# Order of the list and table loads, a split clear, and chunk-wise selection matrices in a three-round graph kernel

**Profiler page.** One profiled execution on the slowest core, in us unless ns is written; L12 is line 12 of the kernel. 1 busy time (PEld: TensorE's weight loads), 2 busy tenths in 40 slices (PEclk: granted clock), 3 DMA queues, 4 the chain that ended last, 5 costly groups with the idle time before them and its releaser, 6 DMA issues.

```text
span 7142.9 us, 47895 instructions
## 1 busy us (share of the span) xinstructions
PE 2668.2 (37%) x11399; PEld 2514.1 (35%) x11399; DVE 1326.7 (19%) x4643; ACT 435.3 (6%) x1186; POOL 4493.7 (63%) x4697
## 2 busy tenths in 40 slices
PE   1545444444444442333323233323333333333323
PEld 0434344343443433333323233323333333333333
DVE  4322222222222221111111111111111111111101
ACT  3201000000000000000000000000000000000000
POOL 3656656656566556666666666665666666666665
PEclk6767767776776765555555555555555555555555
DMA  4111111212111111111111111111111111111111
GB/s 121 53 56 58 59 55 59 59 55 59 55 58 58 56 52 49 51 51 51 51 51 51 50 51 52 50 52 45 53 50 52 50 52 51 51 51 50 52 49 48
DMA packets 282513, 389.05 MB, mean 54 GB/s; under 512 B 86987, under 2 KB 194904, under 8 KB 282472
## 3 DMA queue, kind: packets, MB, share of 16 engines
q0 software_dynamic: 150048, 307.60, 15.1%
q1 hardware_dynamic: 126044, 77.79, 3.6%
q10 hardware_dynamic: 6380, 3.20, 0.2%
HBM read 336.91 MB, written 51.34 MB: 54 GB/s over the span
## 4 chain that ended last, share of the span: by engine, by line
another core or an unknown queue 60%; issue 18%; PE 9%; DVE 7%; DVEq 5%; ACT 1%; POOL 0%; DMA 0%; ACTq 0%; SPq 0%; POOLq 0%
PE bank L723 4%; PE bank L695 3%; DVE win L968 2%; DVE acc L906 2%; DVEq L898 1%; DVEq L968 1%; DVEq L906 1%; PE bank L649 0%; DVE stats L792 0%; ACT acc L421 0%; POOL rows L348 0%; PE bank L630 0%; DVEq L161 0%; DVE acc L920 0%
## 5 line engine op out<-in xcount | busy, mean ns | idle before, releaser
L348 POOL DMA_INDIRECT rows<-table,idx x4625 | 4430.6, 958 | 2594.3 <-issue 1438.5
L723 PE MATMUL bank<-win,rows 128*128 128x48 f32 x6252 | 1448.0, 374 | 2775.5 <-issue 2711.9
L723 PEld LDWEIGHTS bank<-win,rows 128*128 128x128 f32 x6252 | 1471.6, 321 | 2770.6 <-issue 2702.7
L906 DVE TENSOR_TENSOR acc<-acc,bank 128x48 f32 x1173 | 237.5, 202 | 5199.5 <-remote 4561.0
L695 PE MATMUL bank<-win,rows 128*128 128x192 f32 x3126 | 709.8, 381 | 606.5 <-DVE win L968 336.6
L695 PEld LDWEIGHTS bank<-win,rows 128*128 128x128 f32 x3126 | 629.1, 228 | 637.4 <-DVE win L968 363.2
L968 DVE TENSOR_SCALAR win<-iota,key,sw_col 128x192 f32<-128x192 f32 x1563 | 506.8, 387 | 35.8 <-issue 34.7
L637 PE MATMUL bank<-ident,h_rows 128*128 128x128 f32 x98 | 37.7, 385 | 709.5 <-issue 619.2
L637 PEld LDWEIGHTS bank<-ident,h_rows 128*128 128x128 f32 x98 | 16.4, 167 | 742.2 <-issue 717.2
L630 PE MATMUL bank<-sums,W1s 128*128 128x192 f32 (+1 forms) x784 | 233.4, 465 | 16.1 <-ACT sums L501 8.1
L630 PEld LDWEIGHTS bank<-sums,W1s 128*128 128x128 f32 x784 | 195.8, 279 | 34.6 <-ACT sums L501 19.7
(11 more groups left out here) (100 smaller groups left out, 1033.2 us busy)
## 6 DMA issues: line engine op xcount, KB each, us to landing
rows<-table,idx POOLq DMA_INDIRECT x4625
table<-st SPq DMA_DIRECT2D x98, 256.0 KB
table<-st SPq DMA_DIRECT2D x98, 64.0 KB
x<-st SPq DMA_DIRECT2D x98, 64.0 KB
x_rows<-x SPq DMA_DIRECT2D x98, 64.0 KB
x_rows<-in_x_dram SPq DMA_DIRECT2D x97, 64.0 KB
h_rows<-table SPq DMA_DIRECT2D x97, 64.0 KB
out_dram<-st SPq DMA_DIRECT2D x97, 64.0 KB
```

Of the source, the lines that this page charges most:

```text
L348: eng.indirect_dma_start(out=rows[:, slot, :], out_offset=None, in_=table[:, :], in_offset=bass.IndirectOffsetOnAxis(ap=idx[:, slot:slot + ...
L723: ins = eng.matmul(agg_ps[v][:, q * W:(q + 1) * W], rows[:, slot, :], window[:, slot, :], start=(k == 0), stop=(k == n - 1))
L906: eng.tensor_tensor(a, a, sums_ps, ALU.add).then_inc(s_acc, 1)
```

**Old kernel.**

- median of 3 runs: 7139.45 us (7136.97 to 7146.33)
- the profiled execution's own time: 7144.77 us
- its span: 7142.9 us
- busy: POOL, PE, PEld, DVE, ACT: 63%, 37%, 35%, 19%, 6%
- granted TensorE clock, mean: 0.575 of full speed

**Computes.**

```python
ew = (weight - weight.min()) / (weight.max() - weight.min() + 1e-8)
def rgcn(h, W, root, b):                       # W: [4, 128, 128]
    m = sum((etype == r)[:, None] * (h[src] @ W[r]) for r in range(4)) * ew[:, None]
    return segment_sum(m, dst, 12500) + h @ root + b
h = relu(layernorm(x))
x = x + rgcn(relu(rgcn(h, W1, root1, b1)), W2, root2, b2)
h = relu(layernorm(x))
out = x + segment_sum(weight[:, None] * h[src], dst, 12500) @ W3.T + b3
```

**Modification.** The list loads move from ScalarE's queue to SyncE's (SP), between the sixth and the seventh block of x. Six blocks instead of two (`EARLY`) have their statistics taken ahead of the lists. The semaphore for the stored table is split in two: the first five blocks, and the rest. ScalarE clears the columns of the first five blocks after the lists and before the remaining blocks; VectorE clears the rest inside round one, at unit 1, ahead of the first add. In rounds two and three the selection matrices, made so far for 16 chunks by one compare and one multiply (two tensor_tensor), are made by one fused tensor_scalar for each chunk, spread over three places between the adds.

```diff
-EARLY = 2
+EARLY = 6
@@ SyncE
-            for b in range(NB):
+            def load_block(b):
                 for lo, hi, n in block_parts(b):
                     eng.dma_start(...).then_inc(s_x[b], 16)
+            for b in range(EARLY):
+                load_block(b)
+            for a, arr in ((0, etype), (1, src), (2, dst), (3, weight)):
+                ...
+            for b in range(EARLY, NB):
+                load_block(b)
@@ ScalarE
-            for a, arr in ((0, etype), (1, src), (2, dst), (3, weight)):
-                ...
             copy_lists(0)
             copy_lists(3)
+            eng.wait_ge(s_tabled[0], TABLED[0])
+            eng.memzero(acc[:, 0:ZB * BT * P]).then_inc(s_zero, 1)
             for b in range(EARLY - 1, NB):
                 table_rows(b)
-            eng.wait_ge(s_tabled, TABLED)
-            eng.memzero(acc[:, 0:ACC // 2]).then_inc(s_zero, 1)
@@ VectorE
-            eng.wait_ge(s_tabled, TABLED)
-            eng.memset(acc[:, ACC // 2:ACC], 0.0).then_inc(s_zero, 1)
+            def clear_rest():
+                eng.wait_ge(s_tabled[1], TABLED[1])
+                eng.memset(acc[:, ZB * BT * P:ACC], 0.0).then_inc(s_zero, 1)
@@ first_round
-                eng.wait_ge(s_zero, 2)
                 def adds(u, v, w):
                     base = bases(u, w)
+                    if first(u, 1):
+                        clear_rest()
+                        eng.wait_ge(s_zero, 2)
@@ fast(r), rounds two and three
-                def compare(c, v, n):
-                    eng.tensor_tensor(window[:, v * UC:v * UC + n, :], iota[:, 0:W].unsqueeze(1).to_broadcast([P, n, W]),
-                                      rel[:, bass.ds(c, n)].unsqueeze(2).to_broadcast([P, n, W]), ALU.is_equal).then_inc(s_eq, 1)
-                def weigh(c, v, n, u):
-                    eng.wait_ge(s_eq, u + ((r - 1) * NU + 1))
-                    slots = window[:, v * UC:v * UC + n, :]
-                    eng.tensor_tensor(slots, slots, wt[:, bass.ds(c, n)].unsqueeze(2).to_broadcast([P, n, W]),
-                                      ALU.mult).then_inc(s_window, 1)
+                def weigh(c, v, lo, hi, last):
+                    for k in range(lo, hi):
+                        ins = eng.tensor_scalar(window[:, v * UC + k, :], iota[:, 0:W], rel[:, bass.ds(c + k, 1)],
+                                                wt[:, bass.ds(c + k, 1)], ALU.is_equal, ALU.mult)
+                    if last:
+                        ins.then_inc(s_window, 1)
@@ unit of fast(r), after the add of group q
-                        if ahead and q == 1:
-                            compare(c, v, n)
-                        if ahead and q == 2:
-                            weigh(c, v, n, u + RING)
+                        if ahead and q > 0:
+                            weigh(c, v, (q - 1) * n // 3, q * n // 3, q == UG - 1)
```

More of the change, by code:

```diff
@@ L135, in build @@
         s_hold = sem("s_hold")
-        s_idx, s_eq, s_window = sem("s_idx"), sem("s_eq"), sem("s_window")
+        s_idx, s_window = sem("s_idx"), sem("s_window")
         s_row = [sem(f"s_row{k}") for k in range(NSLOT)]
@@ L149, in build @@
         s_hload = [sem(f"s_hload{k}") for k in range(XR)]
-        s_x, s_tabled = [sem(f"s_x{b}") for b in range(NB)], sem("s_tabled")
+        s_x, s_tabled = [sem(f"s_x{b}") for b in range(NB)], [sem("s_tabled_a"), sem("s_tabled_b")]
         s_stored = [sem("s_stored0"), sem("s_stored1")]
@@ L235, in block_parts @@
             return [(0, BT - 1, P), (BT - 1, BT, last_rows)]
-        TABLED = 16 * sum(len(block_parts(b)) for b in range(NB))
+        ZB = EARLY - 1
+        TABLED = [16 * sum(len(block_parts(b)) for b in bs) for bs in (range(ZB), range(ZB, NB))]
         def x_blocks(b):
@@ L259, in _ @@
                                   ).then_inc(s_x[b], 16)
+            for b in range(EARLY):
+                load_block(b)
+            for a, arr in ((0, etype), (1, src), (2, dst), (3, weight)):
+                to = lists[a] if arr is weight else lists[a].bitcast(i32)
+                eng.dma_start(to[:, 0:full].rearrange("p (t e) -> p t e", e=P),
+                              arr[0:full * P].rearrange("(t p e) -> p t e", p=P, e=P)).then_inc(s_list[a], 16)
+                if rest:
+                    eng.dma_start(to[0:rest, full:full + P],
+                                  arr[full * P:(C - 1) * P].rearrange("(p e) -> p e", e=P)).then_inc(s_list[a], 16)
+                eng.dma_start(to[rest:rest + 1, full:full + tail_edges],
+                              arr[(C - 1) * P:E].rearrange("(p e) -> p e", p=1)).then_inc(s_list[a], 16)
+                if tail_edges < P:
+                    eng.dma_start(to[rest:rest + 1, full + tail_edges:full + P],
+                                  arr[E - (P - tail_edges):E].rearrange("(p e) -> p e", p=1)).then_inc(s_list[a], 16)
+            for b in range(EARLY, NB):
+                load_block(b)
             def load_x(t, s):
@@ L284, in _ @@
                     eng.dma_start(table0[(b * BT + lo) * P:(b * BT + hi - 1) * P + n, :].rearrange("(t p) d -> p t d", p=n),
-                                  block(b)[0:n, lo:hi, :]).then_inc(s_tabled, 16)
-            eng.wait_ge(s_tabled, TABLED)
+                                  block(b)[0:n, lo:hi, :]).then_inc(s_tabled[b >= ZB], 16)
+            for k in range(2):
+                eng.wait_ge(s_tabled[k], TABLED[k])
             for t in range(XR):
@@ L1006, in fast @@
                 for u in range(RING):
-                    compare(u * UC, u, UC)
-                    weigh(u * UC, u, UC, u)
+                    weigh(u * UC, u, 0, UC, True)
                 sums_ready(r)
```

**Estimate beforehand.** It took POOL's idle setup before unit 4's first index, and POOL's gathers with the ring in rounds two and three, to set the time. 7139 - 18 (setup) - 21 (matrices) = 7100 us, range 7045 to 7165.

**Outcome.** About level: a run takes 0.48% more time than it did.

| | before | after |
|---|---|---|
| median | 7141.72 us (7134.62 to 7146.33, 8 runs) | 7175.19 us (7168.43 to 7182.59, 8 runs) |
| ratio after to before | | 1.0048, 95% interval 1.0037 to 1.0059 |
| span of the profiled execution | 7142.9 us | 7168.9 us |
| instructions in the page's head | 47895 | 52919 |
| VectorE busy, instructions | 1326.7 us, 4643 | 1701.0 us, 7377 |

The kernel is 33 us slower. The setup first: the timeline of VectorE (DVE), ScalarE (ACT) and POOL after the change, start and duration in us.

A forecast was written before the change was run, and what follows sets the result against it.

The forecast's parts named there:

- The setup: Before unit 4's first index: fewer blocks behind the lists and clears off the path, 18 us gained and kept by later rounds.
- the two clears: Setup, between table and first unit: the 5.29 us memset and its 8.96 us wait leave the path to the first unit.
- 5 us for later lists: Setup: the lists, now behind six blocks, may come some 5 us later, cutting the 23 us gain to 18.
- foretold near 144: Setup: ScalarE, with nine blocks left after the lists, ends normalising near 144 us instead of 155.26.
- The matrices: Rounds two and three: replacing the 950 ns tensor_tensor shortens POOL's gathers, counted as 21 us gained.
- the mechanism named: Rounds two and three: VectorE's tensor_tensor is in POOL's way, so a gather takes 964 ns instead of round one's 947.
- a shorter gather gives 53 us back at POOL: Rounds two and three: 17 ns x 3126 gathers; 40%, 21 us, counted because POOL also waits 524.9 us for indices.
- VectorE's longer work on the matrices is off the path: Rounds two and three: about 2.7 us a unit instead of 1.9 costs nothing, VectorE being busy a fifth of the span.
- The way to the other side: Rounds two and three: 16 short instructions between adds delay the next index, with late lists eating the setup's gain; 7296 us; slower: 18%.
- Its price: Rounds two and three, slower case: index waits grow 0.8 us in each of 196 units, 157 us, nothing gained at POOL.

**Why the prediction was wrong.**

It said 7100 us: 18 us from the setup and 21 us from the matrices, both gains. Measured was 7175.2 us, against 7141.7 before.

**The setup: right.** The prediction had ScalarE normalise nine blocks behind the lists instead of 13 and took the two clears off the path, which it put at 23 us, less 5 us for later lists. The flag that ends the work on the lists came 3.0 us later (118.44 instead of 115.46 us), ScalarE's last block ended at 146.7 us (foretold near 144, without the 3.0 us), and the first index of unit 4 came 21.2 us earlier (162.25 instead of 183.45 us). With the setup's part alone the kernel took 7122.0 us beside 7141.0: 19 us where 18 were foretold, kept to the end.

**The matrices: the main cause, and on the wrong side.** With the chunk-wise tensor_scalar alone the kernel took 7190.0 us beside 7141.0, 49 us more, where the forecast had 21 less. Two steps failed.

The first is that a shorter gather gives 53 us back at POOL, of which 40% were counted. The saving at POOL came, by the mechanism named and more of it: the gathers of rounds two and three took 2949.6 us instead of 3011.9, 62 us less. Before, 286 of the 3126 gathers ran beside a tensor_tensor that makes matrices and took 1142 ns on average, the other 2840 took 946 ns. But nothing of it reached the end. A kernel that made no matrices at all in those rounds had 54 us less of gathers and 57 us more of long waits, and took 7146.3 us beside 7144.0. Before, POOL issues for 20.2 us a unit (its gathers and the short gaps between them) and waits 2.9 us; what ends these waits is VectorE's index, and it came no sooner for a faster gather. The 524.9 us of waits for the index had pointed to it; counting 40% of a saving on an engine that is waiting had no ground.

The second is that VectorE's longer work on the matrices is off the path, because VectorE is busy for only a fifth of the span and the matrices are made a ring ahead. The matrices are not needed soon, but the instructions that make them stand between VectorE's adds and the next unit's index in one queue. VectorE hands its indices out in a burst, just before POOL starts again and for some 13 us behind it. In that stretch a unit took VectorE 4.5 us before from index to index, and 6.1 us with the change: the 16 tensor_scalar took 3.7 us (1.16 + 1.16 + 1.39), not the 2.7 of the forecast, whose 0.17 us for one stood in no row of its kind. Two indices come in a burst where there had mostly been three, and in the second unit small instructions of VectorE follow one another at 0.7 to 1.4 us. The waits of POOL rose by 120 us in the two rounds (557.3 to 677.0); less the 62 us of gathers and 8 us of gaps, the rounds' gathering is 49 us longer.

What in the matrices does this was narrowed but not settled. One instruction of 1.77 us added to each unit costs 16 us, 14 tiny ones cost 16 us, and the same 16 tensor_scalar moved behind the unit's adds and finish cost some 22 us less than between them. So length, number and place all count. How the third index of a burst is lost stays open. That VectorE's longer unit starts TensorE's next one too late would be the plain reading: TensorE's third unit ended 11.1 us behind POOL's restart before and 12.8 us with the change. Two kernels speak against it: with the 16 tensor_scalar behind the unit, and with no matrices at all, TensorE ended 9.9 us behind the restart, and the third index was lost all the same (44 of 44 and 34 of 35 cases in round two). Nor do the slow steps follow from the time since the restart or from the number of VectorE's entries. With the change the first slow register, branch or semaphore entry comes 6 to 9 us behind the restart and after 82 to 100 entries of a burst; before, VectorE still ran at full speed 16 us behind it (3709.2 us), and with the 14 tiny instructions it got through some 144 entries in most bursts without a slow one. That the register entries beside the tensor_scalar are to blame was not tried alone.

**The way to the other side.** The prediction had named it, with 18%: short instructions between the adds delay the next index whenever two units finish close together. The direction was right and the mechanism in part: the second index of a burst came 6.1 instead of 4.5 us behind the first, but with the instructions moved out from between the adds 30 of the 52 us were still lost. Its price, 0.8 us in each of 196 units with nothing gained at POOL, was too high: the waits grew by 0.61 us a unit (120 / 196), and the shorter gathers took more than half of that back.

**What to carry to other kernels.**

Before a saving on an engine is counted, look at what its waits do: where it waits for a ring at regular distances, take the work in question out altogether and time that first; here it gave nothing (7146.3 beside 7144.0 us), so a cheaper way to make the matrices had nothing to gain. An instruction's price is not its busy time alone but its place in the queue: ask what stands behind it in the same queue and who waits for that. Splitting one wide instruction into many narrow ones adds their address arithmetic too (VectorE's entries in round two went from 3188 to 5681), and in the kernels here VectorE's slow entries beside the gathers came mostly with those (43 before, 809 after).

**What the runs showed of the hardware.**

- While POOL streams indirect gathers, queues of other engines can step slowly. With the change, VectorE's entries without any data work (register arithmetic, branches) took 0.70 us each in such stretches against 0.04 to 0.08 us just behind POOL's stop, 809 of them in rounds two and three; before there were 43, and with 14 memsets added to each unit one. SyncE's did the same (0.70 us for a MOVE). TensorE, before the change and after it, began the two halves of its matmuls mostly 2.1 to 2.8 us apart, and 0.22 us apart behind the stop, and not for want of rows: before, the rows of one chunk were gathered at 3708.03 us and taken up near 3755 us, where a gather lands some 2.2 us after its start. From 2900 to 4700 us the trace has packets of the two data queues only, none of an instruction queue. The Trainium skill, "Runtime: NRT & Kernel Launch", section "Instruction fetch mechanics", says that each sequencer fetches its instructions through a DMA queue of its own and that this is mostly hidden. No packet in that stretch bears out a starved fetch, so what slows the queues stays open here.
- A gather lasts longer beside a VectorE tensor_tensor with both inputs in SBUF. Before, 286 gathers of rounds two and three overlapped one that makes matrices and took 1142 ns on average, 81 of them over 1.2 us; the other 2840 took 946 ns, none over 1.2 us. The Trainium skill, "SBUF — State Buffer", section "Who interferes with whom", says that an instruction of VectorE with two SBUF inputs contends with GpSimd's reads; by that rule, the trace agrees. The 128x48 tensor_scalar showed no such effect: after the change 890 gathers beside one took 944 ns on average, the other 2236 took 943 ns.
- A narrow tensor_scalar is not shorter in proportion: 16 of 128x48 took 3.53 us, 0.22 us each, and four of 128x192, four times as wide, took 1.25 us, 0.31 us each.
